# A message-passing kernel: z issued in quarters, the basis turned on VectorE, u rows placed by transposes

**Trace summary.** The page is one execution under the profiler, slowest core; times in us unless marked ns, Lnnn a source line. Parts: engine busy times, 40 slices in busy tenths (PEclk is TensorE's granted clock), DMA queues, the critical chain, the costliest instruction groups (busy, mean ns, idle before and its releaser), DMA issues.

```text
span 2059.7 us, 57215 instructions
## 1 busy us (share of the span) xinstructions
PE 1789.3 (87%) x20333; PEld 1151.8 (56%) x20333; DVE 1274.4 (62%) x1813; ACT 1160.1 (56%) x2800; POOL 1506.3 (73%) x1581
## 2 busy tenths in 40 slices
PE   5299999888888998888988898888889898898987
PEld 4166655555555555555555555555555555555555
DVE  6377766666665666666666665665666666666654
ACT  5266655555555555555555555555555555555553
POOL 1777777777777777777777777777777777777772
PEclk9599999999999999999999999999999999999997
DMA  3532332332332332322323323323323233222221
GB/s 101 105 65 62 67 61 56 64 60 56 62 63 53 64 61 55 63 53 62 62 54 62 62 56 61 61 56 59 58 61 61 54 63 61 55 57 55 56 56 42
DMA packets 311281, 125.89 MB, mean 61 GB/s; under 512 B 233399, under 2 KB 283433, under 8 KB 311161
## 3 DMA queue, kind: packets, MB, share of 16 engines
q1 hardware_dynamic: 259985, 73.19, 17.5%
q0 software_dynamic: 50048, 51.35, 12.9%
q10 hardware_dynamic: 1128, 0.26, 0.1%
HBM read 118.67 MB, written 6.00 MB: 61 GB/s over the span
## 4 chain that ended last, share of the span: by engine, by line
POOL 67%; issue 22%; PE 7%; DMA 1%; SPq 1%; DVE 1%; ACT 1%; ACTq 0%; DVEq 0%; POOLq 0%
POOL u_rows L390 67%; PE bank L1029 3%; PE bank L1008 1%; PE bank L1075 1%; SPq L275 1%; PE bank L1036 1%; DMA v_tab<-acc_all 1%; PE spread_ps L1021 0%; PE spread_ps L1117 0%; DMA u_rows<-u_tab,src_e 0%; PE bank L1003 0%; ACTq L430 0%; PE bank L902 0%; DMA loc_bc<-loc_tab 0%; PE bank L1117 0%
## 5 line engine op out<-in xcount | busy, mean ns | idle before, releaser
L390 POOL DMA_INDIRECT u_rows<-u_tab,src_e x1564 | 1499.8, 959 | 516.9 <-issue 475.4
L700 DVE TENSOR_TENSOR o_sb<-st_sb,spread_ps 128x2048 f32<-128x2048 f32 x391 | 894.4, 2288 | 536.0 <-PE spread_ps L1021 519.6
L1029 PE MATMUL bank<-o_sb,g_sb 128*64 128x256 f32 x6256 | 843.5, 416 | 0.8 <-ACT t_sb L527 0.8
L536 ACT ACTIVATE st_sb<-bank,s_bias 64x256 f32<-64x256 f32 x1564 | 732.9, 469 | 15.5 <-DVE o_sb L700 0.5
L1029 PEld LDWEIGHTS bank<-o_sb,g_sb 128*64 128x64 f32 x6256 | 448.3, 147 | 249.6 <-issue 65.0
L1008 PE MATMUL bank<-ident,u_rows 128*128 128x128 f32 x1564 | 290.1, 310 | 186.8 <-DMA u_rows<-u_tab,src_e 186.2
L546 ACT CAST bt_sb<-bank 128x128 bf16<-128x128 f32 x391 | 103.6, 265 | 466.9 <-PE bank L1014 466.8
L1008 PEld LDWEIGHTS bank<-ident,u_rows 128*128 128x128 f32 x1564 | 212.5, 197 | 233.6 <-DMA u_rows<-u_tab,src_e 211.2
L1075 PEld LDWEIGHTS bank<-hot,t_sb 128*65 128x65 f32 x3128 | 220.9, 142 | 163.2 <-issue 162.5
L524 ACT ACTIVATE tt_sb<-bank,z_bias 128x256 f32<-128x256 f32 x391 | 185.2, 474 | 151.6 <-PE bank L1029 106.8
L1075 PE MATMUL bank<-hot,t_sb 128*65 128x42 f32 x3128 | 268.1, 238 | 0.5 <-ACT t_sb L527 0.5
(11 more groups left out here) (111 smaller groups left out, 272.5 us busy)
## 6 DMA issues: line engine op xcount, KB each, us to landing
loc_bc<-loc_tab SPq DMA_DIRECT2D x391, 126.0 KB
u_rows<-u_tab,src_e POOLq DMA_INDIRECT x1564
v_win<-v_tab SPq DMA_DIRECT2D x391, 15.8 KB
basis<-edge_attr SPq DMA_DIRECT2D x24, 256.0 KB
v_tab<-acc_all SPq DMA_DIRECT2D x6, 375.0 KB
u_tab<-basis SPq DMA_DIRECT2D x6, 250.0 KB
out<-x_sb SPq DMA_DIRECT2D x2, 750.0 KB
x_sb<-x SPq DMA_DIRECT2D x3, 375.0 KB
```

What stands on the lines that cost most here:

```text
L390: pool.indirect_dma_start(out=u_rows[:, g % UR, j, :], out_offset=None, in_=u_tab[:, :], in_offset=bass.IndirectOffsetOnAxis(ap=src_e[:, g ...
L536: last = nc.scalar.activation(tiles[h * D:(h + 1) * D, j], s_ps[r][part].rearrange("p (q e) -> p q e", q=2), ACT.Identity, bias=s_bias[par ...
L700: return nc.vector.tensor_tensor(o_sb[:, r, :, :].rearrange("p c (j e) -> p j c e", j=TILES), st_sb[:, r, :].rearrange("p (j e) -> p j e", ...
L1029: last = nc.tensor.matmul(z_ps[h * D:(h + 1) * D, 0:2 * P], g_sb[:, c, :], o_sb[:, r, c, 2 * h * P:(2 * h + 2) * P], start=(c == 0), stop= ...
```

**Old kernel.**

| | before |
|---|---|
| median of 3 runs | 2067.31 us (2066.52 to 2070.91) |
| profiled execution, its own time | 2061.51 us |
| its span in the profile | 2059.7 us |
| busy: PE, VectorE (DVE), ScalarE (ACT), GpSimd (POOL) | 87%, 62%, 56%, 73% |
| granted TensorE clock, mean of the core | 0.927 of full speed |
| first gather starts, last gather ends | 48.23 us, 2024.36 us |
| last of the sums added to the result | 2038.62 us |

**Task.**

```python
p1 = jnp.tanh(p @ pp_W1 + pp_b1) @ pp_W2 + pp_b2            # p = relu(layernorm(x))
inter = jnp.concatenate([p1[idx_i], p1[idx_j]], axis=-1)    # idx_i = src, idx_j = dst
inter = (inter @ pi_W1 + pi_b1) @ pi_W2 + pi_b2
inter = (inter @ pi_W3).reshape(inter.shape[0], D, N_BASIS)
i1 = jnp.einsum('ecb,eb->ec', inter, basis)                 # basis: edge_attr, 8 per edge
i1 = jnp.tanh(i1 @ ii_W1 + ii_b1) @ ii_W2 + ii_b2
out = x + jax.ops.segment_sum(i1, idx_j, num_segments=6250)
```

**Modification.** PE's z (16 products per group) is issued in four quarters, with u rows and v window, the turning of tanh's result, the spread, and the segment sum between them. z comes one group later in the pipeline, and what follows it one or two. `o_sb` has four buffers in place of two, `bt_sb` eight, and `t_ps` two. PE no longer turns the basis: VectorE does with one `transpose` for four groups, which permutes edges inside a group, so ScalarE's copy of it is gone, ScalarE writes `st_sb` in the permuted order, and the local destinations are worked out with 16 small operations per piece in place of one. The u rows go through PE with `is_transpose` ahead of the v window, and the v window takes two products in place of four.

```diff
-        bt_sb = sb("bt_sb", [P, 2, P], bf16)
-        o_sb = sb("o_sb", [P, 2, FC, GE])
+        bt_sb = sb("bt_sb", [P, BR, P], bf16)
+        o_sb = sb("o_sb", [P, OR, FC, GE])
...
-        z_ps, t_ps = bank[6][:, 0:2 * P], bank[6][:, 2 * P:2 * P + TILES * D]
+        z_ps = bank[6][:, 0:2 * P]
+        t_ps = [bank[5][:, 2 * P:4 * P], bank[4][:, 2 * P:4 * P]]
...
-                        nc.scalar.copy(bt_sb[:, n % 2, :], bt_ps[n % 2]).then_inc(bt_ready, 1)
...
+            def turn(m):
+
+                g = m * BT
+                dve.wait_ge(part3, g // PIECE + 1)
+                if g >= BR:
+                    dve.wait_ge(spread_ready, g - BR + BT)
+                nc.vector.transpose(
+                    bt_sb[:, g % BR:g % BR + BT, :].rearrange("p g e -> p (g e)"),
+                    b_parts[:, g % (2 * PIECE):g % (2 * PIECE) + BT, :, :].rearrange("p g t q -> p (g t q)")
+                ).then_inc(turned, 1)
+
             def places(k):
                 g = slice(k * PIECE, k * PIECE + span_of(k))
-                nc.vector.tensor_tensor(
-                    loc_e[:, :].rearrange("p (g j) -> p g j", j=TILES)[:, g, :],
-                    dst_e[:, :].rearrange("p (g j) -> p g j", j=TILES)[:, g, :],
-                    start_bc[:, g].unsqueeze(2).to_broadcast([P, span_of(k), TILES]), ALU.subtract
-                ).then_inc(loc_ready, 1)
+                to = loc_e[:, :].rearrange("p (g a) -> p g a", a=TILES)
+                of = dst_e[:, :].rearrange("p (g j) -> p g j", j=TILES)
+                for a in range(TILES):
+                    of_a = slice(QT * a, QT * (a + 1))
+                    for j in range(TILES):
+                        last = nc.vector.tensor_tensor(to[QT * j:QT * (j + 1), g, a], of[of_a, g, j],
+                                                       start_bc[of_a, g], ALU.subtract)
+                last.then_inc(loc_ready, 1)
...
+                if of(3):
+                    pe.wait_ge(o_ready, seen(3))
+                    if of(4):
+                        pe.wait_ge(tt_ready, seen(4))
+                    z_part(0)
                 if of(0):
...
+                    place_rows(u_rows[:, u, :, :], u % 2, False)
                     pe.wait_ge(v_in[u % VR], n * (16 // VR) + 16 * (u // VR + 1))
                     pe.wait_ge(hot_t_ready, seen(0))
-                    if of(2):
-                        pe.wait_ge(st_ready, seen(2))
-                    sum_v(u)
-                    pe.wait_ge(u_in[u], n * (64 // UR) + 64)
-                    place_rows(u_rows[:, u, :, :], u % 2, False).then_inc(s_ready, 1)
-                    if u == 0:
-                        pe.wait_ge(part3, (n >> 4) + 1)
-                    transpose_parts(b_parts[:, ring(n, 2 * PIECE, u), :, :], u % 2).then_inc(bt_ps_ready, 1)
+                    add_v(u).then_inc(s_ready, 1)
+                if of(3):
+                    z_part(1)
+                if of(4):
+                    pe.wait_ge(tt_ready, seen(4))
...
+                    t_transposes(u % 2).then_inc(t_ps_ready, 1)
+                if of(3):
+                    z_part(2)
                 if of(1):
...
-                    spread_basis((u - 1) % 2).then_inc(spread_ready, 1)
-                if of(2):
-                    pe.wait_ge(o_ready, seen(2))
-                    if of(3):
-                        pe.wait_ge(t_ready, seen(3))
-                    z_group(u % 2).then_inc(z_ready, 1)
-                if of(3):
-                    pe.wait_ge(t_ready, seen(3))
-                    pe.wait_ge(hot_ready, seen(3))
...
+                    spread_basis((u - 1) % BR).then_inc(spread_ready, 1)
+                if of(5):
+                    pe.wait_ge(t_ready, seen(5))
+                    pe.wait_ge(hot_ready, seen(5))
...
                     last.then_inc(seg_ready, 1)
-                if of(2):
-                    pe.wait_ge(tt_ready, seen(2))
-                    t_transposes(u % 2).then_inc(t_ps_ready, 1)
+                if of(3):
+                    z_part(3).then_inc(z_ready, 1)
```

More of the change, by code:

```diff
@@ L48, in program @@
     HR = 4
+    OR = 4
+    BR = 8
+    BT = 4
     PIECE = 16
@@ L56, in program @@
     assert NP * NPP == N and PART * TILES + FULL * GE == E and F == FC * P and NG <= PIECE * PIECES
-    assert 3 * NB <= QT and 2 * D == P and RQ <= P
+    assert 3 * NB <= QT == 32 and UN % BR == 0 and 2 * D == P and RQ <= P
     ctx = ExitStack()
@@ L110, in program @@
         dcur = sb("dcur", [P, TILES])
+        dhot = sb("dhot", [P, TILES])
         hot_blk = o_sb[:, 1, :, :]
@@ L141, in program @@
         xn = node_area[:, 0:NPP * D].rearrange("p (i d) -> p i d", d=D)
+        loc_rows = o_sb[0:RQ, OR - 1, 0:2, :].rearrange("q c e -> q (c e)").bitcast(bf16).rearrange(
+            "q (b j p) -> q b j p", b=RB, j=TILES)
         bn = node_area[:, NPP * D:NPP * (D + 6)].rearrange("p (i s) -> p i s", s=6)
@@ L208, in program @@
         st_ready = sem("st_ready")
-        bt_ps_ready = sem("bt_ps_ready")
-        bt_ready = sem("bt_ready")
+        turned = sem("turned")
         spread_ready = sem("spread_ready")
@@ L223, in program @@
         g_s = sem("g_s")
-        g_parts = sem("g_parts")
         g_ps = sem("g_ps")
+        g_turned = sem("g_turned")
         g_st = sem("g_st")
@@ L252, in program @@
         N_WEIGHTS = 8
-        STEPS = range(NG + 5)
+        STEPS = range(NG + 6)
         def has(g):
@@ L527, in copy_t @@
                 return nc.scalar.copy(t_sb[:, r, :, 0:D].rearrange("p (h q) c -> p q h c", h=2),
-                                      t_ps.rearrange("p (q h c) -> p q h c", q=2, h=2))
+                                      t_ps[r].rearrange("p (q h c) -> p q h c", q=2, h=2))
             def copy_st(r):
-                tiles = st_sb[:, r, :].rearrange("p (q j e) -> p j q e", q=2, j=2)
+                tiles = st_sb[:, r, :].rearrange("p (a q j e) -> p j q a e", a=TILES, q=2, j=2)
                 for j in range(2):
@@ L536, in copy_st @@
                         last = nc.scalar.activation(tiles[h * D:(h + 1) * D, j], s_ps[r][part].rearrange(
-                            "p (q e) -> p q e", q=2), ACT.Identity, bias=s_bias[part, 0:1])
+                            "p (q a e) -> p q a e", q=2, a=TILES), ACT.Identity, bias=s_bias[part, 0:1])
                 return last
@@ L550, in _ @@
                         copy_st(n % 2).then_inc(st_ready, 1)
-                    if has(n - 2):
-                        g = n - 2
+                    if has(n - 4):
+                        g = n - 4
+                        act.wait_ge(t_ps_ready, g + 1)
+                        if g >= 2:
+                            act.wait_ge(seg_ready, g - 1)
+                        copy_t(g % 2).then_inc(t_ready, 1)
+                    if has(n - 3):
+                        g = n - 3
                         act.wait_ge(z_ready, g + 1)
@@ L564, in _ @@
                     copy_st(0)
-                    nc.scalar.copy(bt_sb[:, 0, :], bt_ps[0])
                     act.drain().then_inc(g_st, 1)
@@ L697, in _, with products @@
                     v_three(c - 1)
-            def products(r):
+            def products(r, to):
                 return nc.vector.tensor_tensor(
-                    o_sb[:, r, :, :].rearrange("p c (j e) -> p j c e", j=TILES),
+                    o_sb[:, to, :, :].rearrange("p c (j e) -> p j c e", j=TILES),
                     st_sb[:, r, :].rearrange("p (j e) -> p j e", j=TILES).unsqueeze(2).to_broadcast(
@@ L724, in split_first @@
                 if k >= 2:
-                    dve.wait_ge(bt_ps_ready, (k - 1) * PIECE)
+                    dve.wait_ge(turned, (k - 1) * (PIECE // BT))
                 nc.vector.tensor_copy(parts_of(k)[:, :, :, 0:NB], basis_of(k)).then_inc(part1, 1)
@@ L768, in _ @@
                 split_third(0)
+                turn(0)
                 dve.wait_ge(start_made, 1)
@@ L773, in _ @@
                 for n in STEPS:
-                    if n == 4:
+                    if n == 6:
                         dve.wait_ge(acc_zero, 1)
-                    if has(n - 4):
-                        g = n - 4
+                    if has(n - 6):
+                        g = n - 6
                         start = dve.value_load(base_row[0:1, g:g + 1], min_val=0, max_val=N - W)
@@ L795, in _ @@
                             places(k)
+                    if n % BT == 2 and has(n + 2):
+                        turn((n + 2) // BT)
                     if has(n + 1):
@@ L811, in _ @@
                         dve.wait_ge(st_ready, g + 1)
-                        if g >= 2:
-                            dve.wait_ge(z_ready, g - 1)
+                        if g >= OR:
+                            dve.wait_ge(z_ready, g - OR + 1)
                         dve.wait_ge(spread_ready, g + 1)
-                        products(g % 2).then_inc(o_ready, 1)
+                        products(g % 2, g % OR).then_inc(o_ready, 1)
                 dve.wait_ge(acc_done, NG)
@@ L826, in _ @@
```

(75 more changed lines are left out.)

11 lines of the change are left out of this document (removed).

**Estimate beforehand.** The prediction took GpSimd's gathers, not PE, to bound the kernel. From 2067 us it added 9 for transposes, 2 for locations and 1 for the tail: 2079 us, range 2064 to 2097 us.

**Outcome.** Slower: a run takes 1.2% more time than it did.

The changed kernel takes 2093.39 us (median of 8 runs, 2088.39 to 2105.42) against 2068.49 us before (10 runs, 2066.08 to 2070.91): ratio 1.0124, 95% interval 1.0105 to 1.0143. It is slower by 1.2%, and its runs spread over 17 us where those before spread over 5 us.

A forecast was written before the change was run, and what follows sets the result against it.

The forecast's parts named there:

- the change leaves the gathers alone: GpSimd's gathers of u rows: the claim that the change does not touch them, 1,564 gathers of 959 ns.
- GpSimd bounds, and PE's saved work is worth nothing: Four gathers take about 5.05 us, PE 4.15 us between z's; work taken off PE and ScalarE gains nothing on the path.
- The wait of z's first quarter for tanh: On PE, for tanh of the group before: under 1 us a step, leaving PE below 5.05 us.
- The transposes, +9 us: On VectorE next to the gathers: 98 new one-source operations on cast-sized tiles, about 0.09 us each, +9 us.
- The row it took for a cast's price: Profile row of a gather next to a 0.42 us cast: 1.07 us, against 0.94 us for a gather alone.
- the prediction's strongest rival: Transposes do not slow gathers, small operations disturb them less than the one did: 2065 us; chance within 0.2% 0.28.
- The locations, +2 us: On VectorE: one operation for 16 groups becomes 16 small two-source ones, about 0.1 us per piece, +2 us.
- The tail, +1 us: At the kernel's end: two more steps for the add, put at +1 us.
- The last group's chain is the same length: In the tail: the last group's row, product, z and sum take as long as before, behind the +1 us.

**Why the prediction was wrong.**

The forecast was 2079 us with a range of 2064 to 2097 us, slower than before. The direction was right and the time inside the range, but the shift was sized at half of what came (12 us against 24.9), and given to the wrong parts. The step that failed is "the change leaves the gathers alone": the new order of the steps was put at nothing on the path, and it cost 26.5 us of holds and 6 us of tail in the profiled execution, where the sum had 12 us, 9 of them for transposes that hold no gather. That the total still fell inside the range is luck.

**GpSimd bounds, and PE's saved work is worth nothing: right.** Four gathers take some 5.05 us, and PE's step stayed below (4.72 us in a stretch where it waits for no gather). PE lost 84 us of busy time for nothing, and a kernel with PE's old order, lags and buffers and the rest of the change (fewer products for the u rows and the v window, the basis turned on VectorE, ScalarE's copy gone) took 2065.9 us, ratio 1.0002 (0.9992 to 1.0012). The wait of z's first quarter for tanh was put under 1 us a step; it measures 0.66 us.

**The transposes, +9 us: wrong.** The prediction priced them at about 0.09 us of held gather each, as operations like the casts because their tiles have the same size. The row it took for a cast's price is a misreading: the gather of 1.07 us starts at 1046.40 us, when the cast (1045.97 us, 0.42 us long) is over, and inside hot_t, the operation behind it, which starts at 1046.31 us. Cast and subtract do hold a gather that starts inside them, but the transposes don't: none of 19 gathers that started inside one was longer than 0.95 us, though one takes 0.70 us. With 96 of the 98 left out the kernel was no faster (2100.12 us), and with all of them under PE's old order it was as fast as before, as the prediction's strongest rival had it for the transposes.

**The locations, +2 us: wrong.** None of 51 gathers that started in the 16 small operations was held.

**The tail, +1 us: right in kind, far too small.** "The last group's chain is the same length" left out that in the last steps PE's fixed order makes each stage of the last group wait for the next step. From the last group's row products to the last add it is 12.35 us before and 18.40 us after: 6 us.

**What the sum left out is the main cause: gathers are held longer.** VectorE runs the short operations that it had all along behind its products (the add of the sums, casts, subtracts, and the comparisons hot_t and hot that make the 0/1 matrices). A gather of GpSimd that starts inside a cast, a subtract or a comparison takes longer than the 0.94 to 0.95 us of an undisturbed one. Under the new order, with its lags, 179 gathers are held for 45.0 us in place of 120 for 18.5 us. Most of that is length and not number: near the start of hot_t and at the casts, 63 gathers are held for 23.8 us where 55 at the same places were held for 3.1 us. All gathers take 1529.3 us in place of 1499.8 us. Since the gathers are the bound, all of that is in the time; with the 6 us of the tail it makes the 36.8 us between the two spans, but for 1 us. It is shown from two sides. With PE's order put back, and the lags, waits and buffers that go with it, gather time was 1502.6 us and the kernel took 2065.9 us. With PE's new order kept and only a wait added that starts VectorE's short operations later in the step, gather time was 1504.0 us and the kernel took 2076.12 us, the rest being mostly the tail.

**Why the holds are longer, as far as the traces show it.** Before, VectorE stopped for PE ahead of the add of the sums in nearly every step (383 of 386); after, the add comes two steps later, finds its sums ready, and the short operations follow the products without a stop (384 of 384). In steps with no operation on the basis or the locations, a gather that starts 0.10 to 0.23 us behind the start of hot_t is let go between hot_t and hot where VectorE stopped for the add (71 of 72 such gathers in seven traces), and at the end of hot where it did not (109 of 110). Three of the kernels have both kinds of steps, so this is not a difference between programs. For gathers at casts the changed kernel has the longer holds as well (mean 0.56 us against 0.12 us), but there two kernels without the stop did not have them.

**What stays open.** An unbroken burst does not make a kernel slow by itself: with the add, and its wait, moved behind the short operations under PE's old order the kernel became faster (2056.16 us, ratio 0.9958); in its trace few gathers start close behind hot_t (2, against 36 before), and those at casts are held little (mean 0.03 us). Why a stop of VectorE in the same step shortens a hold isn't known. That the place of the steps against the gathers sets how many are held is argued from these runs; no run shifted it alone by known steps.

**What to carry to other kernels.**

Where GpSimd's gathers are the bound, work saved on PE and ScalarE is worth nothing, and what VectorE runs next to the gathers is worth more than its busy time says: look at single gathers that are longer than the rest, and at what VectorE ran when they started. Such holds depend on where a gather starts and on whether VectorE stops for another engine in that step, so a change of the step order moved the time by over 1% here with no work to blame for it. A lag that lets VectorE run without a stop is no gain as such. One added wait or one moved operation on VectorE is a cheap thing to try (the wait gave back some 14 us here, from ratio 1.0124 to 1.0055, and a moved operation made the kernel before 8.7 us faster, from 2064.86 to 2056.16 us). Two more steps of lag cost a drain once, 6 us here: count them with the engine's fixed order in mind, not by the dependences alone.

**What the runs showed of the hardware.**

- A gather's issue (0.94 us) that starts inside a VectorE cast, a subtract, a memset or the bf16 compare hot_t is lengthened until that operation, or the next one behind it, is nearly done; one already under way at the operation's start mostly is not (the exceptions are at the products, below). A memset of 5.61 us, in the timeline of before:

```profile
86.67 5.61 DVE L762 MEMSET acc_all<- 65x6656 f32 x1 [1.33 <-issue]
87.17 0.94 POOL L390 DMA_INDIRECT u_rows<-u_tab,src_e  x1 [0.30 <-issue]
...
88.42 4.81 POOL L390 DMA_INDIRECT u_rows<-u_tab,src_e  x1 [0.30 <-issue]
```

  The second gather ends 0.95 us after the memset's end at 92.28. The one before it, inside the memset as well, is not held in the record; spans on GpSimd are rough, so that may be a matter of where its records begin.
- How long it lasts goes with VectorE's stops: behind the start of hot_t (0.10 to 0.23 us) the hold ends before the next operation in 71 of 72 gathers where VectorE had to wait for the add of the same step, and at the end of the next one in 109 of 110 where it had not.
- Products that read PSUM (2.29 us) hold almost none: none of 628 gathers that started inside them before, 46 of 625 after, all in the last 0.6 us of the products: by up to 0.46 us in steps that have a cast behind them, by at most 0.07 us in the others. Why a cast that has not begun does that isn't known.
- VectorE's transpose of a 128 x 512 bf16 tile takes 0.70 us. No gather that started well inside one was held, in any of the kernels (19 in the changed one). The 14 that started in its last 0.10 us, where hot_t begins, were held 0.36 to 0.45 us in the changed kernel.
- A VectorE operation on 32 partitions and 16 elements takes 0.18 us, so the 16 of them take about 3 us where the one on 128 x 64 took 0.21 us.
